# Layer 0's score stacks built by engines instead of DMA, two-engine weight splitting, a per-group output product and a new order of work in a three-block attention kernel

### What is the reference?

```python
def _L0(value=ctx, key=ctx, query=x):
    v, k, q = (t.reshape(B, -1, 16, 16) @ w for t, w in ((value, wv), (key, wk), (query, wq)))
    scores = where(mask == 0, -1e20, einsum('bqhd,bkhd->bhqk', q, k))
    attn = softmax(scores / sqrt(256))
    attention = einsum('bhqk,bkhd->bqhd', attn, v).reshape(B, S, E) @ w_out + b_out
    x = layernorm(attention + query, g1, beta1)
    ff = relu(x @ w_ff1 + b_ff1) @ w_ff2 + b_ff2
    return layernorm(ff + x, g2, beta2)

def _L1(x, ctx):
    h = _layernorm(x, ln1_g, ln1_b)
    x = x + _mha(h, h, h, sa_wq, ..., tgt_mask)
    h = _layernorm(x, ln2_g, ln2_b)
    x = x + _mha(h, ctx, ctx, ca_wq, ..., None)
    h = _layernorm(x, ln3_g, ln3_b)
    return x + relu(h @ ff_w1 + ff_b1) @ ff_w2 + ff_b2
```

### Which lines change?

In layer 0 the stack DMAs and fills are gone. The planner's steps "qp" compute q per pair of slots, with a weight tile whose columns already repeat each feature for the three rows: PE writes the product, ACT writes it to the stack with a column scale that is -1 in the low rows and 0 elsewhere, plus the constant column, and DVE adds the product to that. For k, ctx is loaded straight from memory into the stack layout (`k_raw`, in the buffers of the probabilities), ACT makes the negated rounded rows ("kt"), and an add ("ka", seven of eight on POOL) makes the stack. The exponentials of layer 0 wait until all these adds are done, as they overwrite `k_raw`. The weights' high parts are made by ACT and the low parts by POOL, in pieces of 512 columns rather than 256. The output product is done in two steps, one per feature group. ctx in feature order is loaded later, into x's buffer, for layer 2. The share that sets the number of warm-up products falls from 0.6 to 0.25, which leaves 12 of them between the steps besides the 7 and 5 at the start, and the ranks of all steps are given one by one. The planner's costs are changed too.

```diff
-PIECE = 256
+PIECE = 512
...
-WARM_US, WARM_SHARE, WARM_MOST, WARM_FIRST, WARM_NEXT = 0.22, 0.6, 40, 7, 5
+WARM_US, WARM_SHARE, WARM_MOST, WARM_FIRST, WARM_NEXT = 0.22, 0.25, 40, 7, 5
...
+ADD_ON = {(s, c): "gpsimd" if s or c else "vector" for s in range(LANES) for c in range(PAIRS)}
...
-            p.add(G, ("split", n, 0, i), "split", [(G, ("load", n, 0))] + before)
+            p.add(A, ("split", n, 0, i), "split", [(G, ("load", n, 0))])
+            p.add(G, ("split", n, 0, i), "split", [(A, ("split", n, 0, i))] + before)
...
+            if l == 0:
+                for c in range(PAIRS):
+                    step = ("qp", 0, s, c)
+                    p.add(T, step, "qp", ([(G, ("load", "xT1", 0))] if s else []) + ([(T, ("qp", 0, s, c - 1))] if c else []), takes=("one", step))
+                    p.add(A, step, "qp", [(T, step)])
+                    p.add(V, step, "qp", [(A, step)], gives=[("one", step)])
+                    p.add(A, ("kt", 0, s, c), "kt", [(Y, ("rows", 0, s))] + ([(G, ("load", "kraw1", 0))] if s else []))
+                    p.add(ADD_ON[s, c], ("ka", 0, s, c), "ka", [(A, ("kt", 0, s, c))])
+            else:
+                p.add(T, ("q", l, s), "q", stream + weights, takes=[("one", ("q", l, s)), ("qT", ("q", l, s))])
+                p.add(A, ("q", l, s), "q", [(T, ("q", l, s))])
+                p.add(V, ("q", l, s), "q", [(A, ("q", l, s))], gives=[("one", ("q", l, s))])
+            for r, part in enumerate((0, 0, 1) if l else ()):
...
+                    if l == 0:
+                        shift = shift + [(ADD_ON[other, c], ("ka", 0, other, c)) for other in range(LANES) for c in range(PAIRS)]
...
-            stored += [(G, ("load", "wo", 0))] if l else [(A, ("fold", 0, 0))]
-            p.add(T, ("o", l, s), "o", stored, takes=("one", ("o", l, s)))
-            p.add(V, ("o", l, s), "y", [(T, ("o", l, s)), (G, (("rx", 0, s), ("rs", 1, s), ("rs", 3, s))[l])],
+            for f in range(FT):
+                stored = [(V, ("nz", l, s, f)), (G, ("load", "wo", 0)) if l else (A, ("fold", 0, 0))]
+                p.add(T, ("o", l, s, f), "o", stored + ([(T, ("o", l, s, 0))] if f else []),
+                      takes=None if f else ("one", ("o", l, s)))
+            p.add(V, ("o", l, s), "y", [(T, ("o", l, s, FT - 1)), (G, (("rx", 0, s), ("rs", 1, s), ("rs", 3, s))[l])],
                   gives=[("one", ("o", l, s))])
 
...
-DMA_OF = {(kind, l, s, r): "sync" for kind in ("stq", "stk") for l in range(3) for s in range(LANES) for r in range(3)}
-DMA_OF.update({("stk", 0, s, r): "scalar" for s in range(LANES) for r in range(3)})
+DMA_OF = {(kind, l, s, r): "sync" for kind in ("stq", "stk") for l in (1, 2) for s in range(LANES) for r in range(3)}
...
+                def raw_pairs(s, first, last, name):
+
+                    rows_of = dram["ctxT"][s].rearrange("(i c) t -> i c t", c=PAIRS)[:, first:last]
+                    for r in range(R_ROWS):
+                        dst = k_raw[r::PARTS, s, 2 * first:2 * last].rearrange("p (c n) t -> p c (n t)", n=2)
+                        sp.dma_start(dst, rows_of).then_inc(landed[name], 16)
+
+                sp.dma_start(consts[:], dram["consts"]).then_inc(landed["consts"], 16)
+                sp.wait_ge(raw_cleared, 1)
+                raw_pairs(0, 0, 1, "kraw0_first")
+                sp.wait_ge(raw_cleared, 2)
+                raw_pairs(0, 1, PAIRS, "kraw0")
 
                 for step in BY["sync"]:
...
+                    if kind == "ka":
+                        c = step[3]
+                        pool.wait_ge(k_changed.sem, k_changed.after(step_of("kt", step)))
+                        dst = pair_of(k_stack, s, c)
+                        nc.gpsimd.tensor_tensor(dst, dst.bitcast(F32), pair_of(k_raw, s, c), ALU.add
+                                                ).then_inc(k_added["gpsimd"].sem, 1)
                     elif kind == "split":
 
                         raw, hi, lo = split_piece(l, step[3])
-                        if not past("pool", landed[l], 16):
-                            pool.wait_ge(landed[l], 16)
-                        nc.gpsimd.tensor_copy(hi, raw).then_inc(split_hi.sem, 1)
-                        pool.wait_ge(split_hi.sem, split_hi.after(step))
+                        if not past("pool", split_hi.sem, split_hi.after(step)):
+                            pool.wait_ge(split_hi.sem, split_hi.after(step))
                         nc.gpsimd.tensor_tensor(lo, raw, hi.bitcast(F32), ALU.subtract).then_inc(split_lo.sem, 1)
...
+                        if l == "kraw1":
+                            pool.wait_ge(raw_cleared, 3)
+                            for r in range(R_ROWS):
+                                pool.dma_start(k_raw[r::PARTS, 1],
+                                               dram["ctxT"][1].rearrange("(i c) t -> i c t", c=PAIRS)
+                                               ).then_inc(landed[l], 16)
+                        else:
+                            pool.dma_start(*loads[l]).then_inc(landed[l], 16)
                     elif kind == "v0":
...
+                    elif kind == "split":
+                        raw, hi, lo = split_piece(l, step[3])
+                        if not past("act", landed[l], 16):
+                            act.wait_ge(landed[l], 16)
+                        nc.scalar.activation(hi, raw, ACT.Copy).then_inc(split_hi.sem, 1)
+                    elif kind == "qp":
+
+                        nc.scalar.activation(pair_of(q_stack, s, step[3]), d.rearrange("p a q -> p (a q)"), ACT.Identity,
+                                             bias=col[:, C_QS:C_QS + 1], scale=less[:, LESS_Q:LESS_Q + 1]).then_inc(ev, 1)
+                    elif kind == "kt":
+
+                        c = step[3]
+                        if not past("act", k_rows_set[s], 16):
+                            act.wait_ge(k_rows_set[s], 16)
+                        raw_landed = landed["kraw1" if s else "kraw0" if c else "kraw0_first"]
+                        if not past("act", raw_landed, 16 * R_ROWS):
+                            act.wait_ge(raw_landed, 16 * R_ROWS)
+                        nc.scalar.activation(pair_of(k_stack, s, c), pair_of(k_raw, s, c), ACT.Identity,
+                                             bias=col[:, C_KS:C_KS + 1], scale=less[:, LESS_K:LESS_K + 1]
+                                             ).then_inc(k_changed.sem, 1)
...
+                        if l == 0:
+                            for made in (("ka", 0, other, c) for other in range(LANES) for c in range(PAIRS)):
+                                added = k_added[ADD_ON[made[2:]]]
+                                if not past("act", added.sem, added.after(made)):
+                                    act.wait_ge(added.sem, added.after(made))
...
-
-                if not past("dve", landed["cols"], 16):
-                    dve.wait_ge(landed["cols"], 16)
-                nc.vector.tensor_copy(k_stack[:, 0].rearrange("p n s -> p (n s)"),
-                                      col[:, C_KS:C_KS + 1].to_broadcast([P, SLOTS * S])).then_inc(stacks_filled[0], 1)
-
-                if not past("dve", landed["consts"], 16):
-                    dve.wait_ge(landed["consts"], 16)
-                nc.vector.tensor_copy(ident_bf[:], ident)
-                nc.vector.tensor_copy(ident_swap[:, 0:HROWS], ident[:, HROWS:P])
-                nc.vector.tensor_copy(ident_swap[:, HROWS:P], ident[:, 0:HROWS]).then_inc(ident_ready, 1)
+                nc.vector.memset(k_raw[:, 0, 0:2], 0.0).then_inc(raw_cleared, 1)
+                nc.vector.memset(k_raw[:, 0, 2:SLOTS], 0.0).then_inc(raw_cleared, 1)
+                nc.vector.memset(q0_w.rearrange("p c (x r) -> p c x r", r=PARTS)[:, :, :, R_ROWS:PARTS], 0.0)
+                nc.vector.memset(k_raw[:, 1], 0.0).then_inc(raw_cleared, 1)
+
+                dve.wait_ge(landed["consts"], 16)
+                nc.vector.tensor_reduce(less[:], ident.rearrange("p (i r) -> p r i", r=PARTS)[:, 1:R_ROWS], AX.X, ALU.add,
+                                        negate=True).then_inc(less_ready, 1)
                 dve.wait_ge(heads_product, 1)
-                nc.vector.tensor_scalar(q0_w[:], one_ps[:, 1, 0, 0:P], E ** -0.5 / HD ** -0.5, None, ALU.mult
-                                        ).then_inc(q0_ready, 1)
+                q0_from = one_ps[:, 1, 0, 0:P].rearrange("p (x c) -> p c x", c=PAIRS).unsqueeze(3)
+                nc.vector.tensor_scalar(q0_w.rearrange("p c (x r) -> p c x r", r=PARTS)[:, :, :, 0:R_ROWS],
+                                        q0_from.to_broadcast([P, PAIRS, P // PARTS, R_ROWS]),
+                                        E ** -0.5 / HD ** -0.5, None, ALU.mult).then_inc(q0_ready, 1)
...
+                    elif kind == "qp":
+
+                        dve.wait_ge(ev, evac_count(step, 1))
+                        dst = pair_of(q_stack, s, step[3])
+                        nc.vector.tensor_tensor(dst, d.rearrange("p a q -> p (a q)"), dst.bitcast(F32), ALU.add
```

(91 more changed lines are left out.)

197 lines of the change are left out of this document (89 added, 108 removed), and 7 rows, old and new, of tables (COST, LOAD_KB).

### What does the profiler show before the change?

How to read it: one execution, slowest core, us unless ns; L and a number is a source line. 1 busy time by engine, 2 the same in 40 slices (tenths; PEclk the granted TensorE clock), 3 DMA queues, 4 the chain that set the end, 5 groups by cost and what they waited for, 6 DMA issues and landing times. The chain is left out here.

```text
span 228.4 us, 3950 instructions; the slowest of 8 cores (221.6 to 228.4 us)
## 1 busy us (share of the span) xinstructions
PE 201.0 (88%) x1585; PEld 138.1 (60%) x1585; DVE 143.1 (63%) x266; ACT 87.0 (38%) x135; POOL 76.6 (34%) x131
## 2 busy tenths in 40 slices
PE   8638889669899999879999889988898999999994
PEld 3314355346498997737756567566544555698993
DVE  2851998912954075966959964586996985834101
ACT  4702047346434221130372454711126756433120
POOL 7300145692936269230015737924000103021000
PEclk9988999958999999999999999999799999999999
DMA  5594257910500400070352240423230310000011
GB/s 119 173 376 182 90 150 164 229 35 3 190 8 0 141 0 0 0 276 3 141 164 117 80 175 16 142 84 118 77 138 4 128 62 6 1 0 3 1 45 46
DMA packets 8945, 21.05 MB, mean 92 GB/s; under 512 B 1212, under 2 KB 1612, under 8 KB 8672
## 3 DMA queue, kind: packets, MB, share of 16 engines
q0 software_dynamic: 2128, 9.12, 13.1%
q1 hardware_dynamic: 5648, 9.84, 12.1%
q10 hardware_dynamic: 1152, 1.85, 2.4%
HBM read 10.45 MB, written 0.52 MB: 48 GB/s over the span
## 5 line engine op out<-in xcount | busy, mean ns | idle before, releaser
L1023 DVE TENSOR_REDUCE m_tok<-pair_ps 128x4 f32<-128x1024 f32 x48 | 55.9, 1215 | 13.2 <-PE pair_ps L1325 13.0
L917 ACT ACTIVATE probs<-pair_ps 128x1024 f32<-128x1024 f32 x48 | 46.6, 1018 | 33.4 <-PE pair_ps L1325 33.4
L1078 DVE TENSOR_TENSOR y<-one_ps,res 128x512 f32<-128x512 f32 x10 | 6.9, 691 | 40.2 <-PE one_ps L1292 21.2
L1292 PE MATMUL one_ps<-ff_w,hid 128*128 128x256 f32 x128 | 29.4, 379 | 0.0
L1135 PE MATMUL one_ps<-hT,ff_w 128*128 128x256 f32 x192 | 26.3, 290 | 1.1 <-DVE hT L1003 1.1
L1325 PE MATMUL pair_ps<-q_stack,k_stack 64*128 64x256 f32 x192 | 23.5, 343 | 4.2 <-DMA q_stack<-nmT 3.9
L1135 PEld LDWEIGHTS one_ps<-hT,ff_w 128*128 128x128 f32 x192 | 24.1, 188 | 3.0 <-issue 1.3
L1343 PE MATMUL one_ps<-probs,v_ones 128*32 128x256 f32 x384 | 25.3, 385 | 0.0
L1292 PEld LDWEIGHTS one_ps<-ff_w,hid 128*128 128x128 f32 x128 | 23.5, 190 | 2.7
L901 ACT ACTIVATE hid<-one_ps,col 128x256 f32<-128x256 f32 x32 | 13.4, 470 | 29.1 <-PE one_ps L1135 29.1
L1325 PE MATMUL pair_ps<-k_stack,q_stack 64*128 64x256 f32 x192 | 24.0, 340 | 0.3 <-DMA q_stack<-qT 0.2
(11 more groups left out here) (111 smaller groups left out, 271.6 us busy)
## 6 DMA issues: line engine op xcount, KB each, us to landing
q_stack<-qT SPq DMA_DIRECT2D x15, 256.0 KB, 2.5
ff_w<-in_ff POOLq DMA_DIRECT2D x4, 512.0 KB, 4.6
ff_w<-in_ff POOLq DMA_DIRECT2D x2, 1024.0 KB, 6.0
k_stack<-ctxT ACTq DMA_DIRECT2D x6, 256.0 KB, 4.2
ff_w<-in_qkv POOLq DMA_DIRECT2D x2, 768.0 KB, 4.7
k_stack<-kT SPq DMA_DIRECT2D x6, 256.0 KB, 2.4
k_stack<-ctxT SPq DMA_DIRECT2D x6, 256.0 KB, 2.5
row<-in_rows POOLq DMA_DIRECT2D x2, 512.0 KB, 7.6
```

The costliest lines, as they stand in the source:

```text
L917: nc.scalar.activation(probs[:, UNIT["probs", key], kt].rearrange("p n s -> p (n s)"), pair_ps[:, UNIT["pair", step]].rearrange("p h k s - ...
L1023: nc.vector.tensor_reduce(found, pair_ps[:, UNIT["pair", step]], AX.X, ALU.max).then_inc(taken(step).sem, 1)
L1292: mm = nc.tensor.matmul(d[:, t], hid[:, k, P * t:P * t + P], ff2_w[:, l, k], start=(k == t == 0), stop=(k == NF - 1), skip_group_check=True)
```

### How long did it take before?

| what | value |
|---|---|
| time, median of 3 runs (range) | 231.89 us (231.68 to 232.37) |
| the profiled execution's own time | 230.25 us |
| its span on the slowest core, core 3 | 228.4 us |
| spans of the eight cores | 221.6 to 228.4 us |
| mean granted TensorE clock of the cores | 0.968 to 0.992 |
| PE busy in the span | 201.0 us (88%), 1585 matmuls |
| DVE busy | 143.1 us (63%) |
| ACT busy | 87.0 us (38%) |
| POOL (GpSimd) busy | 76.6 us (34%) |

### What was expected?

The prediction took the late start, stack fills and DMAs before the first maximum, as the bound, with PE and DVE nearly gapless afterwards. 231.9 - 8 - 1.5 - 2 + 1.5 = 221.9, say 221.5 us, range 213 to 229.

### What happened to the run time?

The kernel now needs 1.2% less time.

| | before | after |
|---|---|---|
| time, median (range) | 231.78 us (231.46 to 232.37) | 229.18 us (228.37 to 229.72) |
| ratio, 95% interval | | 0.988 (0.9835 to 0.9924) |
| the profiled execution's time, its span | 230.25, 228.4 us | 229.05, 226.9 us |
| mean granted TensorE clock of the cores | 0.968 to 0.992 | 0.916 to 0.952 |
| PE, DVE, ACT busy | 201.0, 143.1, 87.0 us | 193.9, 155.7, 101.4 us |

The kernel is 2.6 us faster, where 10.4 were forecast. In some executions one die of the chip runs slower; the ratios leave these out, the medians of the times do not. This is the profile after, on its slowest core (core 5). First the start, from the timeline; it answers to the earlier trace rows.

The account below looks back on a forecast made before the run.

Parts of the forecast that it names:

- The first maximum at about 11 us: Start of layer 0: with fills and twelve 256 KB DMAs off the path, the first row maximum begins 11 us earlier.
- Net gain at the first exponentials: about 8 us: Layer 0: the 11 us earlier start, less 2.8 us for four q adds on DVE between lane 0's maxima.
- POOL's seven adds end near 20 us and do not decide it: Layer 0: POOL's adds, perhaps 1.5 us each, must end before the first exponentials but were not expected to delay them.
- DVE's adds between the maxima: Layer 0: four q adds between a lane's eight maxima, about 0.7 us each, giving back 2.8 us for lane 0.
- The clock and the warm-ups: PE: 2 us gained as fewer warm-ups delay real work, 1.5 us more lost to the clock with 24 of 100 left.
- The way to the other side: Clock falls at four or more further waits, 3.5 us each, maxima gain little: near 234 us; chance of slower 0.10.
- The output product in halves: Three layers: only half the product remains after the last normalisation, perhaps 0.8 us each, partly hidden: 1.5 us gained.
- An earlier start should carry through to the end: After the first maximum: two lanes keep PE and DVE busy almost without a gap, so the start's gain should last.

### Why was the prediction too large by a factor of four?

The prediction was 221.5 us with 213 to 229, and the time was 229.18 us: the direction was right, the size was not. The main cause is that the changed kernel gives back in layer 0 and at a lower clock what its earlier start gains. In layer 0 the exponentials wait for POOL's last add, and POOL's instructions block DVE; and with 24 of 100 warm-up products left, PE works longer at its lower clock level. With the warm-up share restored the kernel took 225.8 us, with POOL made to wait for DVE in two places 226.47 us, and with both 223.72 us, against 229.18 us as changed. The wait for POOL's last add is read from the trace; no run took it away.

- **"The first maximum at about 11 us" failed.** It came at 16.3 us (median of the cores), 5.1 us earlier than before and not 11. Two steps ahead of it weren't counted: ACT's table load of 1.28 us behind the first product of q, and DVE's preparation of layer 1's mask, which stood ahead of the add for k. Beside POOL's adds two instructions of that preparation took 1.39 and 1.06 us instead of 0.43 and 0.17. But this is not what the time lacked: with both steps taken out of the way the first maximum began at 13.8 us, and the kernel took 229.09 us.
- **"Net gain at the first exponentials: about 8 us" failed, and with it "POOL's seven adds end near 20 us and do not decide it".** The gain there was 0.8 us (31.9 to 31.1). The price of an add was near (1.27 us, 1.5 forecast), but POOL did the last one at 30.07 us. It stood behind weight loads that wait for a product on PE, and that product stood behind the small DVE instructions that negate the maxima. ACT then waited 2.23 us, and that add was the last thing to come. The adds were taken as a sum of durations, while their place in POOL's order set their end.
- **PE's part in the new product for q was put at nothing.** The prediction counted only DVE's adds between the maxima, and their price was right (0.68 us each, 0.7 forecast). But the product itself, now done per pair of slots, took 11.2 us of PE instead of 2.2, and held 6.9 us of the chain of waits from 15 to 60 us. With the warm-ups restored and POOL waiting, the first exponential came 2.8 us earlier than in the kernel before (29.1 and 31.9 us, medians), and yet layer 0's output sum of lane 0 no earlier (52.1 and 51.9 us). No run changed this product, so its share stays open.
- **What blocked DVE was not in the prediction at all.** On every core a 128x16 instruction of DVE took 4.22 or 4.23 us instead of 0.18 beside four POOL instructions in a row, and PE waited 3.56 us behind it; three others took 1.55, 1.18 and 1.30 us. With POOL waiting for DVE in two places lane 0's output sum in layer 0 began 3.8 us earlier, and the time was 2.7 us shorter.
- **The clock and the warm-ups were mis-sized.** The prediction took 2 us of gain for work that no longer stands behind warm-ups and 1.5 us of loss for the clock. Restoring the share of 0.6, which gives 68 warm-up products in the new order, made the kernel 3.4 us faster, where 0.5 us slower was implied. The clock fell from 0.968 to 0.992 on the cores to 0.916 to 0.952; on one core it was 0.77 at 150 to 180 us and came back to 1.00 with the warm-ups. In the old order the same cut of the share changed the time by a factor of 1.0026 (0.999 to 1.0062), so there the two terms do nearly cancel; in the new one they do not. The way to the other side that the prediction named, a clock that falls at more waits and maxima that gain little behind the adds, describes much of what happened: by the mean clocks the time at the lower level rose from 3 to 15 us on a core to 21 to 38 us. Only the 234 us put to it were too many.
- **The output product in halves was mis-sized the other way.** 1.5 us were forecast; put back into one step, the kernel took 233.28 us, 4.1 us more. Most of that isn't placed in a stage.
- **"An earlier start should carry through to the end" failed for the start it was meant for.** It rested on PE and DVE being busy for 13.06 and 13.42 of 15 us, which holds from 30 to 45 us only; from 45 to 60 us DVE was busy for 6.16 us. Of the 5.1 us gained at the first maximum 0.8 were left at the first exponential, and none at the output sum. Elsewhere it depends: what POOL's waits freed in layer 0 (3.8 us) was still there at the last sum (medians 222.2 and 218.3 us), while the 0.8 us that fewer warm-ups freed in the old order were gone at layer 1's first maximum.
- **What did bring the gain was not forecast.** From the end of feed-forward 0 to the end of layer 1 the changed kernel makes up 5.2 us (3.6 behind at 90 us, 1.6 ahead at 153 us). Of these, 4.3 us are made before layer 1's first maximum. The old order with fewer warm-ups doesn't show this gain, so it isn't the removal of warm-ups; and with the output product whole the stretch up to that maximum is as short as with it in halves (8.4 us, against 12.7 before, medians of four cores), so that part isn't the halves either. The order and the splitting on two engines remain; neither was tried alone, and their shares stay open.

### What carries over to other kernels?

When work moves from DMA to engines, ask where it stands in the engine's order, and what waits for its last piece: here seven adds of 1.27 us were harmless as a sum, but the last one released the exponentials. Count every engine's part of the moved work: here the product for q cost PE 9 us more, and no term stood for it. A small DVE instruction on the critical path must not meet a row of POOL instructions; compare its duration with that of its equals elsewhere in the trace, and let POOL wait where they differ. Warm-up products should be cut by trial in the order in which they will run: the same cut of the share cost nothing that could be measured in one order and 3.4 us in the other.

### What did the runs show of the hardware?

A DVE instruction held up by POOL was not let in between POOL's back-to-back instructions: it took 4.22 us, until the last of four had ended, and it did so on all eight cores. Of the pair that negates a maximum, the instruction with one SBUF input (L1107) was held up as well (1.55 and 1.30 us instead of 0.16), not only the one with two (L1110), while maxima that read PSUM kept their 1.2 us. And a lower clock that comes with fewer warm-up products does not cost what it seems to: with the mean clock at 0.917 to 0.939 instead of 0.968 to 0.992 the old order lost 0.26%, within its uncertainty, while the new order, at 0.916 to 0.952 instead of 0.961 to 0.977, was 3.4 us slower.
